# Cross-attention with an FP4 feed-forward layer: weight halves formed on VectorE, attention in bank-sized pieces, gating split between ScalarE and GpSimd

**Trace summary.** One profiled execution on the slowest core, in us unless ns is written; L12 is line 12 of the kernel. 1 busy time (PEld: TensorE's weight loads), 2 busy tenths in 40 slices (PEclk: granted clock), 3 DMA queues, 4 the chain that ended last, 5 costly groups with the idle time before them and its releaser, 6 DMA issues.

```text
span 209.1 us, 2610 instructions; the slowest of 8 cores (203.6 to 209.1 us)
## 1 busy us (share of the span) xinstructions
PE 181.7 (87%) x777; PEld 104.2 (50%) x777; DVE 146.1 (70%) x222; ACT 122.2 (58%) x284; POOL 141.9 (68%) x98
## 2 busy tenths in 40 slices
PE   6329999994595998929899999999999999999991
PEld 6329574432374867619443544355444544444440
DVE  0433589948878889778888999868977988452022
ACT  2022532759999598969485578665955775641000
POOL 1333007968878997849999486999997699845000
PEclk9955799888666799995598889999888998889998
DMA  5999998100007980896455882226659255555214
GB/s 118 290 330 365 331 341 194 52 0 3 0 6 134 290 176 2 187 200 116 94 110 151 200 235 67 53 52 129 121 40 208 56 100 94 110 100 100 50 39 163
DMA packets 54581, 28.27 MB, mean 135 GB/s; under 512 B 50779, under 2 KB 50907, under 8 KB 54056
## 3 DMA queue, kind: packets, MB, share of 16 engines
q1 hardware_dynamic: 54280, 28.11, 56.8%
q10 hardware_dynamic: 288, 0.00, 0.1%
HBM read 14.48 MB, written 1.05 MB: 74 GB/s over the span
## 4 chain that ended last, share of the span: by engine, by line
PE 63%; DMA 11%; ACT 9%; POOL 6%; issue 5%; DVE 3%; SPq 1%; ACTq 0%; DVEq 0%; POOLq 0%
PE tp L892 23%; PE sc L906 11%; PE tp L812 7%; DMA dnT<-in_wkT 6%; PE tp L879 4%; PE tp L906 4%; POOL half L472 4%; PE sc L802 3%; ACT probs L1062 3%; DMA gu<-half 3%; POOL w_raw L280 3%; PE tp L774 3%; DMA xT<-half 2%; PE tp L864 2%; PE sc L848 2%
## 5 line engine op out<-in xcount | busy, mean ns | idle before, releaser
L892 PE MATMUL tp<-gu,xT 128*128 128x512 f16 (+1 forms) x288 | 63.0, 384 | 0.3 <-DMA xT<-half 0.3
L472 POOL TENSOR_TENSOR half<-w_raw,half 128x1024 f16<-128x1024 f32 (+1 forms) x23 | 47.1, 2051 | 13.2 <-ACT half L468 13.2
L257 POOL TENSOR_TENSOR w_raw<-w_raw,w_rec 128x1024 f32<-128x1024 f32 (+1 forms) x17 | 31.8, 1883 | 24.5 <-DVE w_rec L252 24.4
L892 PEld LDWEIGHTS tp<-gu,xT 128*128 128x128 f16 x288 | 29.3, 102 | 33.5 <-issue 17.0
L268 DVE SCALAR_TENSOR_TENSOR w_raw<-sq,w_raw 128x1024 f32<-128x1024 f32 (+1 forms) x23 | 26.8, 1167 | 6.7 <-ACT sq L263 6.6
L468 ACT ACTIVATE half<-w_raw 128x1024 f16<-128x1024 f32 (+1 forms) x23 | 23.6, 1024 | 10.1 <-POOL w_raw L280 5.5
L263 ACT ACTIVATE sq<-w_raw 128x1024 f32<-128x1024 f32 (+1 forms) x23 | 23.1, 1002 | 7.3 <-DVE w_raw L274 4.8
L906 PE MATMUL sc<-dnT,gu 128*128 128x512 f16 x99 | 24.3, 403 | 0.0
L280 POOL TENSOR_TENSOR w_raw<-w_raw,w_amax 128x1024 f32<-128x1024 f32 (+1 forms) x12 | 22.3, 1860 | 0.4 <-DVE w_raw L274 0.3
L227 DVE TENSOR_REDUCE w_amax<-w_raw 128x64 f32<-128x1024 f32 (+1 forms) x17 | 19.5, 1170 | 3.9 <-DMA w_raw<-in_ffn_w 3.9
L274 DVE SCALAR_TENSOR_TENSOR w_raw<-sq,w_raw 128x1024 f32<-128x1024 f32 (+1 forms) x16 | 18.3, 1143 | 0.3
(11 more groups left out here) (110 smaller groups left out, 267.6 us busy)
## 6 DMA issues: line engine op xcount, KB each, us to landing
w_raw<-in_ffn_w SPq DMA_DIRECT2D x16, 512.0 KB, 15.7
x_res<-in_x SPq DMA_DIRECT2D x2, 512.0 KB, 6.9
dnT<-in_wkT SPq DMA_DIRECT2D x1, 1024.0 KB, 11.9
dnT<-in_wvT SPq DMA_DIRECT2D x1, 1024.0 KB, 14.6
gu<-in_wqT SPq DMA_DIRECT2D x1, 1024.0 KB, 16.1
wo<-in_woT SPq DMA_DIRECT2D x1, 1024.0 KB, 7.6
out<-x_res SPq DMA_DIRECT2D x4, 256.0 KB, 2.3
gu<-half SPq DMA_TRANSPOSE x17, 4.5
```

The source lines that it names most:

```text
L257: nc.gpsimd.tensor_tensor(blocks(u.values[n]), blocks(u.values[n]), per_block(u.rec[n]), ALU.mult) \
L472: engine.tensor_tensor(halves_of(kind, n, 1), whole_of(kind, n), halves_of(kind, n, 0), ALU.subtract) \
L892: last = nc.tensor.matmul(bank_of(name)[:, 0:width], yT[:, a, c, t * P:(t + 1) * P], gu[:, units_[0]:units_[-1] + 1, :, w, c * P:(c + 1) * P],
```

**Starting point.**

| | before |
|---|---|
| time, median of 3 runs | 204.24 us |
| span of the profiled execution, slowest core | 209.1 us |
| span of the other cores | 203.6 to 207.8 us |
| TensorE busy | 181.7 us (87%), 777 matmuls |
| VectorE busy | 146.1 us (70%) |
| ScalarE busy | 122.2 us (58%) |
| GpSimd busy | 141.9 us (68%) |
| chain that ended last | TensorE 63%, DMA 11%, ScalarE 9%, GpSimd 6% |
| gating product on VectorE (L1498) | 24 of 451 ns, 10.6 us |
| SiLU on ScalarE (L1176) | 24 of 448 ns, 10.7 us |

**Computes.**

```python
x = x + attention(layernorm(x), ctx, ctx, w_q, b_q, w_k, b_k, w_v, b_v, w_o, b_o)   # 16 heads of 32, 77 context rows
x = x + ffn(layernorm(x), w_gate, w_up, w_down)                                     # D = 512, inner = 1408

def fp4_quant_dequant(x):            # blocks of 16 along the last dimension
    scale = jnp.maximum(jnp.max(jnp.abs(xb), axis=-1, keepdims=True) / 6.0, 1e-12)
    idx = jnp.searchsorted(_MID, jnp.abs(xb / scale))
    return _GRID[idx] * jnp.sign(xb) * scale          # grid 0 0.5 1 1.5 2 3 4 6

def ffn(x, w_gate, w_up, w_down):
    gate, y = fp4_linear(x, w_gate), fp4_linear(x, w_up)   # both operands are quantised first
    return fp4_linear(silu(gate) * y, w_down)
```

**Patch.**

- Weight units: the second rounding step writes the grid steps as f16. The block scales of a group of units are split into two f16 tables (`w_tables`), and VectorE forms the high and the low half of a unit as two products of the f16 steps with a table. The scale product, ScalarE's copy and GpSimd's subtraction for weights are gone.
- Columns are permuted on the host so that the members of a block lie `run` elements apart (32 for gate, up and y, 8 for down and h) and the inner dimension of a per-block product is contiguous. Each unit is one contiguous piece of DRAM.
- Attention: scores, their maxima and exponentials go by single banks (6, 6 and 4 heads) in an order of their own; queries are computed for pairs of tiles.
- Gating: ScalarE copies the up rows, scaled, to the hidden values (`ups`), which frees the PSUM bank; GpSimd multiplies by the SiLU (`gated_by_pool`).
- The order of the calls is new on every engine, of the loads too, and `h_amax`, `h_rec` lie in `probs`.

```diff
+def blocks(ap, run):
+    return ap.rearrange("p (g k b) -> p g k b", k=BLK, b=run)
             def w_rounded(u):
-                to = squares_of("w", u) if ("w", u) in SCALED_BY_DVE else w_units.values[u]
-                take_steps_away(nc, dve, w_units, u, squares_of("w", u), to)
+                take_steps_away(nc, dve, w_units, u, squares_of("w", u), steps_of(u))
+            def w_high(u):
+                slot, before = HALVES["w", u]
+                dve.wait_ge(w_units.rounded, nth("w_rounded", u))
+                dve.wait_ge(tables_ready[scale_group(u)], 1)
+                need(dve, half_turned[slot], 16 * before)
+                run = w_units.runs[u]
+                nc.vector.tensor_tensor(blocks(halves_of("w", u, 0), run), blocks(steps_of(u), run),
+                                        per_block(table_of(w_steps_high, u), run), ALU.mult).then_inc(high["w"], 1)
+            def w_low(u):
+                run = w_units.runs[u]
+                nc.vector.tensor_tensor(blocks(halves_of("w", u, 1), run), blocks(steps_of(u), run),
+                                        per_block(table_of(w_steps_low, u), run), ALU.mult).then_inc(low["w"], 1)
...
-            def w_low(u):
-                low_half(pool, nc.gpsimd, "w", u)
-            def w_times_scale(u):
-                pool.wait_ge(scales_ready[scale_group(u)], 1)
-                times_scale(nc, pool, w_units, u)
-            def w_high(u):
-                high_half(act, "w", u)
+            def w_tables(k):
+                scales, tops, rests = [group_columns(t, k) for t in (w_amax, w_steps_high, w_steps_low)]
...
+                nc.gpsimd.tensor_tensor(w_rest[:, 0:size], w_split[:, 0:size], scales, ALU.subtract) \
...
+                nc.gpsimd.tensor_tensor(tops, w_split[:, 0:size], w_rest[:, 0:size], ALU.subtract) \
...
+                nc.gpsimd.tensor_tensor(rests, scales, tops, ALU.subtract).then_inc(tables_ready[k], 1)
+            def gated_by_pool(n, t):
+                wait_copied(pool, ("g", n, t))
+                units_ = len(chunk_units(n))
+                nc.gpsimd.tensor_tensor(hidden(n, t), hidden(n, t), silu[:, SILUS[n, t][1], 0:units_ * P], ALU.mult) \
+                    .then_inc(gated_pool, 1)
...
-            def scores(e):
-                    pe.wait_ge(exp_done, e)
+            def scores(e, b):
+                before = [i for i, at in enumerate(SEQUENCE["scores"][0:SEQUENCE["scores"].index((e, b))]) if at[1] == b]
+                if before:
+                    pe.wait_ge(exp_done, nth("exps", *SEQUENCE["scores"][before[-1]]))
-            def exps(e):
+            def exps(e, b):
+                act.wait_ge(smax_done, nth("scores_max", e, b))
+                for h in bank_heads(b):
...
+            def ups(n, t):
+                nc.scalar.activation(hidden(n, t).rearrange("p (u c) -> p u c", c=P),
+                                     bank_of(("g", n, t))[:, 0:units_ * 2 * P]
+                                     .rearrange("p (u m c) -> p u m c", m=2, c=P)[:, :, 1, :],
+                                     ACT.Copy, scale=gu_inv[:, scale_group(2 * n), 1:2]) \
+                    .then_inc(free[FILL["g", n, t][0]], 1)
```

More of the change, by code:

```diff
@@ L53, with bank_heads, fill_banks @@
 CHUNK_HEADS = [range(at // CTX, (at + w - 1) // CTX + 1) for at, w in CHUNKS]
[L57 to L61, removed]
+SCORE_PARTS = [[(g, min(part), len(part)) for g in range(GROUPS)
+                if (part := [h for h in range(g * HG, (g + 1) * HG) if h // PER_BANK == b])] for b in range(SBANKS)]
+def bank_heads(b):
+    return range(b * PER_BANK, min((b + 1) * PER_BANK, HEADS))
+def fill_banks(half, f):
+    heads = [half * HALF + h for c in range(f * len(FILLS[0]), f * len(FILLS[0]) + len(FILLS[f]))
+             for h in CHUNK_HEADS[c]]
+    return sorted({h // PER_BANK for h in heads})
 ROUND_K = 2.0 ** 23 / 12.0
 ROUND_OFFSET = 4096.0 * 1365.0
+GU_RUN, DOWN_RUN = D // BLK, P // BLK
+SPLIT = 2.0 ** 15 + 1.0
 UNITS = IC + (IC + 1) // 2
@@ L113 @@
          for i, (name, slot) in enumerate(SILU_ORDER)}
-LAST_QUERIES = max((("q", g) for g in range(GROUPS)), key=lambda name: FILL[name][2])
+LAST_QUERIES = max((("q", f, pair) for f in range(2) for pair in range(2)), key=lambda name: FILL[name][2])
 SEQUENCE = {
[L119 to L133, removed]
+    "add_bias": (2, 0, 1, 3),
+    "add_residual": (3, 1, 0, 2),
+    "copy_att": (0, 1, 2, 3),
+    "copy_probs": (
+        (0, 0, 0), (0, 0, 1), (0, 1, 1), (0, 1, 0), (1, 1, 0), (1, 1, 1), (2, 1, 0), (1, 0, 0), (1, 0, 1),
+        (2, 1, 1), (3, 1, 1), (3, 1, 0), (2, 0, 0), (2, 0, 1), (3, 0, 1), (3, 0, 0)),
+    "copy_queries": ((0, 0), (0, 1), (1, 1), (1, 0)),
+    "copy_x": (3, 1, 0, 2),
+    "down": (
+        (0, 1), (0, 0), (0, 3), (0, 2), (4, 3), (4, 1), (4, 2), (4, 0), (1, 0), (1, 2), (1, 3), (1, 1), (3, 3),
+        (3, 0), (3, 2), (3, 1), (2, 3), (2, 1), (5, 3), (5, 1), (2, 0), (2, 2), (5, 0), (5, 2)),
+    "exps": ((0, 0), (0, 1), (0, 2), (1, 1), (1, 2), (2, 1), (2, 2), (1, 0), (3, 2), (3, 1), (2, 0), (3, 0)),
+    "gate_up": (
+        (4, 0), (0, 0), (0, 1), (4, 1), (1, 1), (1, 0), (3, 0), (3, 1), (0, 2), (0, 3), (3, 2), (4, 2), (4, 3),
+        (5, 3), (1, 3), (2, 0), (3, 3), (1, 2), (2, 2), (5, 1), (2, 1), (5, 2), (2, 3), (5, 0)),
+    "gated_by_pool": (
+        (4, 0), (0, 0), (0, 1), (4, 1), (1, 1), (1, 0), (3, 0), (3, 1), (0, 2), (0, 3), (3, 2), (4, 2), (4, 3),
+        (5, 3), (1, 3), (2, 0), (3, 3), (1, 2), (5, 1), (2, 2), (2, 1), (5, 0), (2, 3), (5, 2)),
+    "h_bound": (0, 4, 1, 3, 2, 5),
+    "h_factors": (0, 4, 1, 3, 2, 5),
+    "h_high": (0, 4, 1, 3, 2, 5),
+    "h_inverse": (0, 4, 1, 3, 2, 5),
+    "h_low": (0, 4, 1, 3, 2, 5),
+    "h_maxima": (0, 4, 3, 1, 2, 5),
+    "h_over_scale": (0, 4, 1, 3, 2, 5),
+    "h_round": (0, 4, 1, 3, 2, 5),
+    "h_rounded": (0, 4, 1, 3, 2, 5),
+    "h_squares": (0, 4, 1, 3, 2, 5),
@@ L152 @@
     "x_statistics": (1, 0),
[L153 to L156, removed]
+    "y_bound": (0, 1, 2, 3),
+    "y_factors": (0, 1, 2, 3),
+    "y_high": (0, 1, 2, 3),
+    "y_inverse": (0, 1, 2, 3),
     "y_layernorm": (0, 1, 2, 3),
-    "y_low": (0, 1, 3, 2),
-    "y_maxima": (0, 1, 3, 2),
+    "y_low": (0, 1, 2, 3),
+    "y_maxima": (0, 1, 2, 3),
     "y_minus_mean": (0, 1, 2, 3),
-    "y_over_scale": (0, 1, 3, 2),
+    "y_over_scale": (0, 1, 2, 3),
     "y_root": (0, 1, 2, 3),
-    "y_round": (0, 1, 3, 2),
-    "y_rounded": (0, 1, 3, 2),
-    "y_squares": (0, 1, 3, 2),
+    "y_round": (0, 1, 2, 3),
+    "y_rounded": (0, 1, 2, 3),
+    "y_squares": (0, 1, 2, 3),
     "y_statistics": (0, 1, 2, 3),
-    "y_times_scale": (0, 1, 3, 2),
+    "y_times_scale": (0, 1, 2, 3),
+    "y_turn": (0, 1, 2, 3),
 }
-DOWN_LAST = [t for n, t in SEQUENCE["down"] if n == NCH - 1]
+DOWN_LAST = [t for i, (n, t) in enumerate(SEQUENCE["down"]) if t not in [at for _, at in SEQUENCE["down"][i + 1:]]]
 def nth(call, *at):
@@ L179 @@
 SQUARE_ORDER = [
[4 rows of a table removed]
-]
-SCALED_BY_DVE = {("w", 2), ("w", 5), ("w", 8), ("w", 11), ("w", 14), ("h", 1), ("h", 3)}
[4 rows of a table added]
+]
+SCALED_BY_DVE = {("h", 1), ("h", 3)}
+STEPS_IN_PSUM = frozenset()
+LOW_BY_POOL = frozenset()
+GATED_BY_POOL = frozenset((n, t) for n in range(NCH) for t in range(TILES))
 SQUARES = {name: (slot, next((other for other, s in reversed(SQUARE_ORDER[0:i]) if s == slot), None))
@@ L305, in program @@
         gu = sb("gu", [P, IC, 2, 2, D], F16)
+        w_steps_high, w_steps_low = [sb(f"w_steps_{what}", [P, UNITS * UW // BLK - GU_RUN], F16)
+                                     for what in ("high", "low")]
+        w_split, w_rest = [sb(n, [P, (IC - 4) * UW // BLK]) for n in ("w_split", "w_rest")]
         dnT = sb("dnT", [P, IC, D])
@@ L353, in program, with units @@
             at += width
-        def units(kind, values, gain):
+        def units(kind, values, runs, gain):
             counts = [v.shape[1] // BLK for v in values]
-            amax, rec = [sb(f"{kind}_{n}", [P, sum(counts)]) for n in ("amax", "rec")]
+            if kind == "h":
+                amax, rec = [probs[:, 0, n * sum(counts):(n + 1) * sum(counts)] for n in range(2)]
+            else:
+                amax, rec = [sb(f"{kind}_{n}", [P, sum(counts)]) for n in ("amax", "rec")]
             sems = [sem(f"{kind}_{n}") for n in
@@ L363, in units @@
                             for t in (amax, rec)]
-            return Units(kind, values, amaxes, recs, gain, sems), amax
+            return Units(kind, values, runs, amaxes, recs, gain, sems), amax
         def flat(ap):
@@ L479, in turn_halves @@
             wait_low(sp, kind, n)
+            if kind == "w":
+                sp.wait_ge(high["w"], nth("w_high", n))
             slot = HALVES[kind, n][0]
@@ L489, in group_amax, with group_columns @@
                 .rearrange("p (u m b) -> p m u b", m=2, b=D // BLK)
+        def group_columns(table, k):
+            at, end = SCALE_GROUPS[k][0] * UW // BLK, (SCALE_GROUPS[k][-1] + 1) * UW // BLK
```

(402 more changed lines are left out.)

828 lines of the change are left out of this document (341 added, 487 removed), and 46 rows, old and new, of tables (FILL_ORDER, HALF_ORDER, SILU_ORDER, SQUARE_ORDER).

**Outcome.** Run time went up by 10.2%.

The changed kernel takes 224.78 us, the median of 4 runs (224.70 to 224.99), against 204.15 us (203.69 to 204.51): 1.102 times as long, 95% interval 1.099 to 1.105. Forecast were 196.5 us.

A forecast was written before the change was run, and what follows sets the result against it. TensorE bounds the last part outright, so only attention shrinks: about 8 of 10.2 us idle plus 1 us from smaller gaps, less about 1 us of new waits, is 8 us off 204.24, about 196; predicted 196.5 us, range 190 to 204.

The forecast's parts named there:

- The sum of the forecast: Attention: about 8 us of TensorE idle recovered, plus 1 us from smaller gaps, less about 1 us of new waits.
- the 8 us estimated for the f16 products: VectorE, ahead of the second normalised tile: 13 f16 products at half a 1.22 us rounding step add 8 us.
- the cheaper case: VectorE's f16 products take half a rounding step: 8 us for 13 of them, instead of 16 us at full length.
- GpSimd, which has become free: GpSimd loses low halves and scale products, 21.3 and 13.5 us between 40 and 110 us, so takes 24 gating products.
- Of the 10.2 us idle I recover about 8: Attention: TensorE idles 10.2 us, about half waiting for exponentials; about 8 us of it is recovered.
- the two stretches named: Attention from 46 to 60 and 76 to 95 us, where TensorE is busy for 8.39 of 14 and 14.37 of 19 us.
- Gate, up and down products keep their length: TensorE bounds 135 to 174 us, busy 38.71 of 39 us; matmul number and shape unchanged, so length stays.
- The strongest way to the other side: VectorE's f16 products at full rounding-step length cost 8 us more, last hidden chunks 2 us: 206 us; slower 0.14.

**Why the prediction was wrong.**

The forecast was 196.5 us, 190 to 204; measured were 224.78 us, 10% above the kernel before instead of 4% below. The main cause: the change puts 36 us more work on VectorE (146.1 to 182.2 us busy), whose queue runs through every chain of this kernel. The sum of the forecast took about 8 us off attention and had no term for that: the 8 us estimated for the f16 products never entered it, the slower maxima weren't seen, and everything behind the first gate tile was taken to keep its length.

The runs show the cause by the median span of cores with a granted clock above 0.88. The kernel before shows 200.9 us and the changed kernel 221.9 us. With maxima of neighbouring elements alone it is 209.7 us; with the f16 products cut to one run of columns alone, which leaves out nearly all of the weights' halves, 204.4 us; with both 194.9 us. Together that is 27 us, more than the loss of 21 us. The 27 us are an upper bound for the two costs, since the products are taken away and not only made as cheap as forecast, and since the granted clock was higher too (0.93 to 0.97, against 0.90 to 0.94 in the changed kernel). The maxima alone are the cleaner of the two: 12.2 us, with all the work done and the clock about as it was.

- **A cost put at nothing: the block maxima.** The sum took them as unchanged. The permuted layout that makes the f16 products fast puts the members of a block 8 or 32 elements apart for them: a 128x1024 maximum went from 1200 to 1923 ns in the kernel, and by itself from 1220 to 1980 and 1866 ns. That is 17.7 us on VectorE. It could have been seen in the change itself, which puts the members of a block that far apart. The Trainium skill, SBUF — State Buffer, section Door 1: The DMA port swizzle, says that SBUF is read in lines of 16 bytes and that an access pattern pays when it moves to a new line with each element. By that rule both distances (32 and 128 bytes) are slow; the trace agrees.
- **"I estimate the cheaper case" for the f16 products.** Forecast were 8 us for 13 of them, 0.61 us each. Alone one takes 0.69 us, so the size of the instruction was right. In the kernel the means were 1.32 and 1.09 us, 38.5 us for 32 of them, because it waits for GpSimd's product: 0.69 or up to 2.72 us. At 0.69 us the 32 would take 22.1 us; the other 16.4 us are waiting. The trace of before couldn't show this, as none of its large VectorE instructions had both inputs in SBUF: rounding and scaling read PSUM, and the maximum has one input. The Trainium skill, SBUF — State Buffer, section Who interferes with whom, says that a VectorE instruction with two SBUF inputs contends with a GpSimd instruction that reads SBUF. The trace agrees, in both directions: GpSimd went from 2338 to 2668 ns too, and the instructions with at most one SBUF input did not change.
- **"GpSimd, which has become free".** It lost low halves and scale products but only 13 us in all (141.9 to 128.8). Gating took 18.3 us, and each product in the new layout takes 2338 ns instead of 1930 with VectorE idle. With both of VectorE's costs taken away (neighbouring maxima, products cut short), GpSimd was the fullest engine from 135 to 174 us, at 37.05 of 39 us.
- **"Of the 10.2 us idle I recover about 8".** In the two stretches named, TensorE's idle time did fall by 5.5 us, and its waits for exponentials from 5.1 to 3.6 us. But from 60 to 76 us, with VectorE busy for 15.82 of 16 us, it rose by 3.0 us, and VectorE's normalisation and residual now held TensorE up for 6.9 us instead of 1.4. On the profiled cores the gate tiles began at 107.7 us instead of 110.1. With maxima of neighbouring elements and the products cut short they began at 92.9 us: VectorE's new load hid a relief in the attention part, whose size in a kernel that forms all the halves isn't shown.
- **"Gate, up and down products keep their length": the largest miss.** From the first gate tile to the last down product it was 91 to 95 us on the eight cores before and 111 to 112 us after, although the granted clock there was no lower (0.95 after, 0.91 before on the slowest cores). That is 16 us or more, most of the loss. TensorE was full there before, with VectorE at 32.34 of 39 us beside it; afterwards VectorE was at 36.84 of 39 us and then at 29.96 of 31 us, and TensorE waited. The number of matmuls doesn't keep a stretch at its length once something else feeds it too slowly. With maxima of neighbouring elements and the products cut short the stretch is still 96 to 99 us, a little longer than before.
- **The strongest way to the other side had the right place and the wrong size.** It named VectorE's products at full length in its one queue and priced them at 206 us. The price lacked the maxima, the waiting and the stretch behind the first gate tile.

The exchange that the layout makes was nearly even: with the column permutation alone taken back, so that the members of a block are neighbours in all of the chain, the span is 218.9 us instead of 221.9; maxima of weights are 11.8 us cheaper, and the products 13.9 us dearer. So the permutation isn't what loses the time: with or without it, the work moved onto VectorE does (182.2 and 178.2 us busy). What the attention pieces, the gating and the orders are worth each was not separated; together, with both costs gone and the weights' halves left out, they stand 6 us below before.

**What to carry to other kernels.**

Before moving work to an engine, price each instruction in its new operands: a layout that makes one instruction's inner dimension contiguous strides another's, and both have to be in the sum. Count for each VectorE instruction how many of its inputs lie in SBUF; with two, its price here depended on what GpSimd did at that time, and shrinking it didn't take the wait away. And where one engine is already at 70% and stands in every chain, its total after the change is the first number to work out, for the stretch where another engine is full too.

**What the runs showed of the hardware.**

- The 128x8 f16 products of the low halves, both inputs in SBUF, took 788 ns in the mean beside GpSimd's work; a 128x1024 one with GpSimd idle took 692.
- Back to back beside GpSimd's f32 products, the 128x1024 f16 product took 691 to 2717 ns and theirs went from 2338 to 2668 ns. With one input in PSUM, or with one input only, VectorE's instructions stayed at 1224 and 1220 ns.
- The f16 product takes 692 ns when its scales lie side by side and 1225 ns when one scale is repeated 16 times.
- A maximum over members 8 f32 elements apart takes 1980 ns, over members 32 apart 1866 ns: farther apart was a little faster.
- GpSimd's f32 product takes 2338 ns with 8 or 32 scales side by side and 1930 ns with one scale repeated, although the inner step is one element in the first form.
